# Indirect writes of 128 rows instead of 125, and the low weighted rows of all four tiles on ScalarE

## The diff under test

Each indirect write takes all 128 partitions of its tile instead of the 125 that hold edges. Partitions 125 to 127 hold zero rows; their row numbers come from an iota over the whole of `rows_i` and point to spare rows behind the slots, of which there are now 128 x 800. ScalarE makes the low weighted rows of all four tiles of a set (before: VectorE made two of them in one instruction, ScalarE the other two). The shares of the stages in the writing are 188, 40, 65, 35, 65 and 48 tiles (before 170, 36, 58, 32, 60, 44), which leaves 359 to the MLP pass (before 400).

```diff
-ACT_LOWS = 2
+ACT_LOWS = 4
...
-    slots = nc.dram_tensor("slots", (SLOT_ROWS + PN * T, ROW), F32, kind="Internal").ap()
+    slots = nc.dram_tensor("slots", (SLOT_ROWS + P * T, ROW), F32, kind="Internal").ap()
...
                     link(nc.gpsimd.memset(aggT[:], 0.0))
+                    link(nc.gpsimd.iota(rows_i[:], [[1, T]], base=SLOT_ROWS, channel_multiplier=T))
...
                 pool.indirect_dma_start(
-                    slots, bass.IndirectOffsetOnAxis(ap=rows_i[0:TILE, j:j + 1], axis=0),
-                    row_stage[s % 2][0:TILE, k, :], None).then_inc(scatter.scattered[s], 16)
+                    slots, bass.IndirectOffsetOnAxis(ap=rows_i[:, j:j + 1], axis=0),
+                    row_stage[s % 2][:, k, :], None).then_inc(scatter.scattered[s], 16)
...
                             nc.vector.tensor_tensor(in_pairs(hot_high[r], PN + 1), in_pairs(hot_src[r], PN + 1),
-                                                    of_edges(high_pair, s, PN + 1), ALU.mult)
-                            some = slice(0, SET - ACT_LOWS)
-                            nc.vector.tensor_tensor(in_pairs(hot_low[r][:, some, :], PN + 1),
-                                                    in_pairs(hot_src[r][:, some, :], PN + 1),
-                                                    of_edges(low_pair, s, PN + 1)[:, some], ALU.mult).then_inc(
-                                hots_ready, 1)
+                                                    of_edges(high_pair, s, PN + 1), ALU.mult).then_inc(hots_ready, 1)
...
-        UNTIL = (170, 206, 264, 296, 356, 400)
+        UNTIL = (188, 228, 293, 328, 393, 441)
```

More of the change, by code:

```diff
@@ L98, in program @@
     assert (T - PART_FIRST[NPARTS - 1]) * C2 <= BANK and D["edge_rows"].shape == (P, T, ROW)
-    assert 2 * GROUP_MOST * C2 * 2 <= C * 2 * F * 4 and PART_TILES * TILE < OWN and SLOT_ROWS + PN * T < 1 << 24
+    assert 2 * GROUP_MOST * C2 * 2 <= C * 2 * F * 4 and PART_TILES * TILE < OWN and SLOT_ROWS + P * T < 1 << 24
     ROOT_F = math.sqrt(F)
```

## What the kernel has to compute

```python
# layer 0 (layer 1 twice, without edge_weight)
agg = segment_sum((h @ W)[src] * edge_weight[:, None], dst)
# layer 2
e = concatenate([h[src], edge_attr_32], -1)
msg = gelu(e @ mW1 + mb1) @ mW2 + mb2
gate = sigmoid(gelu(e @ gW1 + gb1) @ gW2 + gb2)
agg = segment_sum(msg * gate, dst)
# layer 3
agg = segment_sum(gelu(h @ W_pre + b_pre)[src] * edge_attr_96, dst)
```

## The kernel as it stood

| | |
|---|---|
| median of 3 runs | 2202.53 us (2200.47 to 2210.4) |
| the profiled execution | 2208.53 us, span 2206.9 us |
| TensorE busy | 1736.8 us (79%) |
| VectorE busy | 1534.3 us (70%) |
| GpSimd busy | 1258.2 us (57%) |
| of it the indirect writes, 800 | 1152.9 us, mean 1441 ns |
| ScalarE busy | 807.4 us (37%) |

### Profiler output for the unedited kernel

One profiled execution on the slowest core, in us unless ns is written; L12 is line 12 of the kernel. 1 busy time (PEld: TensorE's weight loads), 2 busy tenths in 40 slices (PEclk: granted clock), 3 DMA queues, 4 the chain that ended last, 5 costly groups with the idle time before them and its releaser, 6 DMA issues. The chain is left out here.

```text
span 2206.9 us, 50936 instructions
## 1 busy us (share of the span) xinstructions
PE 1736.8 (79%) x18502; PEld 1572.7 (71%) x18502; DVE 1534.3 (70%) x3762; ACT 807.4 (37%) x1694; POOL 1258.2 (57%) x996
## 2 busy tenths in 40 slices
PE   0699999998369349532999999999555947999996
PEld 0588888887368249431888888888544647999995
DVE  7888979886613523361888888888544557999992
ACT  1577777775200010031666666666322420000001
POOL 2228888885877577586888888888886100000000
PEclk9999999999579569765999999999777857999996
DMA  2658787785468449125999999898655107999990
GB/s 64 266 203 303 259 286 273 265 285 185 166 217 294 162 139 365 43 79 165 265 274 268 267 273 266 261 271 270 174 170 146 44 0 278 383 381 375 371 342 25
DMA packets 193035, 503.36 MB, mean 228 GB/s; under 512 B 67731, under 2 KB 71731, under 8 KB 181386
## 3 DMA queue, kind: packets, MB, share of 16 engines
q1 hardware_dynamic: 114084, 329.77, 44.6%
q0 software_dynamic: 70768, 106.18, 16.1%
q10 hardware_dynamic: 7920, 64.00, 7.7%
HBM read 341.59 MB, written 157.38 MB: 226 GB/s over the span
## 5 line engine op out<-in xcount | busy, mean ns | idle before, releaser
L1034 POOL DMA_INDIRECT slots<-row_stage,rows_i x800 | 1152.9, 1441 | 272.4 <-issue 227.0
L1988 ACT ACTIVATE m_both<-ps,unpower 128x1536 f32<-128x1536 f32 x147 | 226.6, 1541 | 82.1 <-PE ps L1919 82.1
L1932 PE MATMUL ps<-t,m_both 128*97 128x80 f32 x2350 | 243.1, 258 | 2.3 <-DVE t L2043 2.3
L1265 PE MATMUL ps<-hot_cd,hot_src 125*128 125x300 f16 (+2 forms) x800 | 221.6, 277 | 16.2 <-DVE hot_low L1132 14.6
L2134 PE MATMUL ps<-p_hot,p_msg 128*96 128x80 f32 x2350 | 228.6, 250 | 4.2 <-DVE p_msg L2171 3.8
L1932 PEld LDWEIGHTS ps<-t,m_both 128*97 128x97 f32 x2350 | 221.2, 171 | 12.1 <-DVE t L2043 2.4
L1394 PE MATMUL ps<-step_blocks,store 125*96 125x200 f16 x2000 | 180.3, 251 | 59.8 <-PEq L314 48.8
L1919 PE MATMUL ps<-store,m_sel 125*128 125x192 f16 x2350 | 223.0, 249 | 0.0
L1394 PEld LDWEIGHTS ps<-step_blocks,store 125*96 125x96 f16 x2000 | 177.6, 123 | 62.8 <-issue 62.8
L1267 PE MATMUL ps<-hot_cd,hot_high 125*128 125x300 f16 (+2 forms) x800 | 221.0, 276 | 0.0
L1269 PE MATMUL ps<-hot_cd,hot_low 125*128 125x300 f16 (+2 forms) x800 | 221.0, 276 | 0.0
(11 more groups left out here) (271 smaller groups left out, 2783.3 us busy)
## 6 DMA issues: line engine op xcount, KB each, us to landing
slots<-clear SPq DMA_DIRECT2D x147, 520.0 KB, 5.8
pairs<-slots SPq DMA_DIRECT2D x108, 520.0 KB, 6.6
row_stage<-in_edge_rows POOLq DMA_DIRECT2D x46, 1105.0 KB
m_rows<-slots SPq DMA_DIRECT2D x93, 520.0 KB
p_rows<-slots SPq DMA_DIRECT2D x93, 520.0 KB, 6.4
m_src<-src_rows SPq DMA_DIRECT2D x147, 256.0 KB
p_src<-src_rows SPq DMA_DIRECT2D x147, 256.0 KB
step_blocks<-blocks ACTq DMA_DIRECT2D x30, 1250.0 KB, 8.7
```

The lines of the kernel that those rows point to most:

```text
L1034: pool.indirect_dma_start(slots, bass.IndirectOffsetOnAxis(ap=rows_i[0:TILE, j:j + 1], axis=0), row_stage[s % 2][0:TILE, k, :], None).then ...
L1265: pe.matmul(window(bank), hot_src[r][:, k, :], cells, start=(k == COVER[0]), stop=(k == COVER[-1]))
L1932: mm = pe.matmul(ps[0:F1, SCATTER_BANK + s % 2, 0:WIN_PART], both[i % 3][:, k, 0, :], hot[i % 3][:, k, :], start=(c == 0), stop=(c == C - 1))
L1988: nc.scalar.activation(both[i % 3][:].rearrange("p (q g) b f -> p q (g b) f", g=2)[:, :, :, 0:F], ps[:, 0:Q, 0:4 * F].rearrange("p q (g f) ...
```

## A guess before measuring

The prediction took the MLP pass's end to be set by GpSimd's indirect writes before the change and by arithmetic after it. Sum: 2202 - 45 (pass) + 8 (counting stage) = 2165 us, range 2120 to 2215.

## Measured

The edit saved 4.2% of the run time.

The changed kernel takes 2111.2 us (median of 4 runs, 2106.7 to 2114.5) against 2201.5 us: a ratio of 0.9581, interval 0.9547 to 0.9615. It is 90 us faster. The profiled execution took 2106.7 us, with a span of 2105.1 us; the profiled execution before lay above its median (2208.5 us), so the two profiles are 101.8 us apart, and terms read from them add up to more than the 90 us.

What follows compares the result with a forecast made beforehand.

Steps and rivals of the forecast that it cites:

- That arithmetic, and not the writes, would bind the MLP pass: MLP pass: with 359 tiles left, writes end near 1625 us even at 1.63 us each, before the arithmetic, near 1665 us.
- What the pass gains, forecast as 45 us: MLP pass: it ended some 10 us behind the last rows, near 1700 us; bound by arithmetic it saves 45 us.
- A tenth less per write: GpSimd's indirect writes: 128 rows estimated a tenth cheaper than 125, so the stages before the pass keep their lengths.
- That moved tiles cost their full price in the earlier stages: Stages between counting and pass: 23 more tiles at 1.65 us, 38 us, come back if a write costs as much as now.
- ScalarE's four products: Counting stage: two more products per set, 0.58 to 0.69 us, against 0.44 to 0.71 us idle; close race, 8 us added.

## Looking back

### Why the prediction missed, step by step

The main cause of the gain is the cheaper indirect write. With nothing changed but 128 rows instead of 125 in each write, the kernel takes 2084.4 us against 2204.0, a ratio of 0.9459 (0.9419 to 0.9498); the whole change takes 2111.2 us. The other two parts take some of it back: the larger shares 8.6 us, ScalarE's part 18.2 us.

- **That arithmetic, and not the writes, would bind the MLP pass: right in the outcome, not for the reason given.** The forecast was 147 lots at 4.2 us, 617 us; the pass took 620.9 us, and the granted clock of TensorE stayed at full speed (2.4 GHz) to 1635 us, where before it had been 0.66 to 0.84 between 1550 and 1710 us, in which TensorE waited for rows. But the forecast held that 41 tiles fewer would do it even at the old price, with the writes at an end near 1625 us. With the larger shares alone the last write was issued at 1649.9 us, TensorE still waited 19.2 us for rows and the pass took 646.4 us; with 128 rows alone and all 400 tiles left to it, it took 625.6 us. The cheaper write was enough by itself; the moved tiles took only part of the wait away.
- **What the pass gains, forecast as 45 us: 90.4 us.** The wait was the right one (before, TensorE's matmuls waited 74.7 us for loads of the written rows, and after not at all), its end was mis-sized. The forecast took the pass before to end about 10 us behind the last write, near 1710 us. It ended 49.5 us behind it (last write issued at 1699.9 us, last sums at 1749.4 us), because eight of the 147 lots were still to be done when the last write went out. That is 39 of the missing 45 us: the end was read from the writer and not from the pass's own last instruction. The other end was off as well: 147 lots at 4.2 us from 1040 us come to 1657 us, where the forecast put 1665.
- **A tenth less per write, an assumption that no row of the kernel before showed: too little.** In a quiet stretch a write took 0.97 us instead of 1.19 us, with 0.30 us between writes in both kernels, so 1.27 us instead of 1.49 us, 15% less. The stages between counting and pass, forecast to keep their lengths, lost 26.3 us with 23 tiles more to write.
- **That moved tiles cost their full price in the earlier stages (38 us for 23 tiles): wrong.** With the larger shares alone and 125 rows a write, these stages grew by 18.4 us and the pass lost 64.9 us; the kernel took 2166.1 us, a ratio of 0.9842 (0.9805 to 0.988). GpSimd had been idle for 54.7 us at the barriers between stages, and 32 us of that took up writes. At the new price the shares no longer help: with 128 rows and VectorE's two low products the larger shares made the kernel 2093.0 us, the old ones 2084.4 us, and the four runs of each do not overlap. The pass had hardly any wait left to lose (621.2 us against 625.6), while the stages ahead of it took 14.5 us longer. Both parts cure the same wait, so their gains do not add up.
- **ScalarE's four products, forecast as a close race at +8 us: right in sign, half the size.** The counting stage became 14.9 us longer. With two of the products back on VectorE it ended 17.2 us earlier and the kernel took 2093.0 us instead of 2111.2. ScalarE's wait for TensorE's counts fell from 67.7 us to 2.3 us, and it was busy for 302.7 of the 320 us from 150 to 470 us, before for 243.5: it had become the engine that ends a set.

The sum of the forecast, -45 and +8 us, stands against -90.4, -26.3 and +14.9 us in the profiled executions. The forecast of 2165 us (2120 to 2215) lay too high for the first two of these terms: the end of the pass before, which it read 39 us too early, and the stages ahead of the pass, which it put at no change.

Why 128 rows are cheaper: in these five kernels the price follows the largest count up to 16 that divides the rows. The shortest write took 0.937 us with 112 rows (which leaves out the last 13 edges of every tile) and 0.954 us with 128 (both 16), 0.980 us with 126 (14), 1.186 us with 125 (5) and 2.543 us with 127 (1). The Trainium skill, page DMA: Bandwidth & Descriptors, section "Why a DMA increments its semaphore by 16 and not by 1", says that a transfer uses the largest count of DMA engines up to 16 that divides the slowest dimension of both its sides, which here is the rows; the order of these five prices agrees with that. Divided by that count the rows come in shares of 7, 8, 9, 25 and 127, and the price rises with the share: by 0.206 us from 9 to 25 rows and by 1.357 us from 25 to 127, about 0.013 us a row in both stretches, an estimate from single executions. Why GpSimd's own time should grow with the share is not shown.

### What to carry to other kernels

Give an indirect DMA a row count that divides by 16 or a number near it, padded with rows that go to a spare place: here the shortest write of 125 rows cost a quarter more of GpSimd's time than one of 128, and 127 rows made the kernel 1.8 times as long. Where a consumer trails a writer, read the consumer's own end from its last instruction and count what it still has to do when the last data land; the gain is measured from that end. When two edits cure the same wait, measure them apart: here the second and third only took back part of what the first had gained.

### What the runs showed of the hardware

- The price of an indirect write on GpSimd depends on how its rows divide, and a single row less can more than double it: 0.954 us for 128 rows, 2.543 us for 127, with 8.2 us instead of 4.5 us to land in the median. With 127 rows GpSimd also stood idle for 921.9 us ahead of writes, up to 24.9 us at a time, without a releaser that the profile shows; with 128 it was 227.4 us, 0.30 us at a time.
- The packets of GpSimd's queue went the same way as the price. Against 32368 with 128 rows (and with 112) there were 45168 with 126, 70768 with 125 and 224368 with 127: by division through 800 writes, 16, 48 and 240 more in each write. That fits 16 more for every further group of eight rows in a share, if 128 rows are 16 shares of 8, 126 are 14 of 9, 125 are 5 of 25 and 127 are one. The sizes of the packets in the traces (a row has 520 bytes) say the same: each write has 16 packets of eight rows with 128, 16 of seven with 112, 14 of eight and 14 of one with 126, 15 of eight and 5 of one with 125, 15 of eight and one of seven with 127. Which engine took a packet the traces do not tell.
- VectorE's products slow GpSimd's writes. With two float16 products of a set moved to ScalarE the mean of the 188 writes in the counting stage fell from 1561 to 1314 ns. The size is rough: two kernels that do the same in that stage differed by 0.10 us a write from 150 to 440 us. The Trainium skill, page GPSIMD Engine Reference, section "Key points", names VectorE instructions with two SBUF inputs among those that contend with GpSimd; the moved product has two, and the trace agrees. Single writes of several us remain (8.5 us the longest before, 6.8 us after, at medians of 1.20 and 0.97 us); what one such write waited for is not shown.
